# Expert weights carried in the dispatched rows: rows weighted and tested in the expert stages, two rows summed on GpSimd in the combines

**Profile.** One profiled execution on the slowest core, in us unless ns is written; L12 is line 12 of the kernel. 1 busy time (PEld: TensorE's weight loads), 2 busy tenths in 40 slices (PEclk: granted clock), 3 DMA queues, 4 the chain that ended last, 5 costly groups with the idle time before them and its releaser, 6 DMA issues. The chain is left out here.

```text
span 3134.7 us, 68405 instructions
## 1 busy us (share of the span) xinstructions
PE 2539.9 (81%) x19578; PEld 2059.6 (66%) x19578; DVE 2240.2 (71%) x6587; ACT 1728.4 (55%) x5002; POOL 873.0 (28%) x863
## 2 busy tenths in 40 slices
PE   5899995995476990669999999799996888759992
PEld 4677774995475890547777877466663555559992
DVE  5777774665786567568888886699995888745555
ACT  2343333664574552646666564577774787636663
POOL 0233333665154340500100011000001244534442
PEclk9899997998687995779999999899998999869996
DMA  5111112333421221400000000000001000012225
GB/s 202 51 54 59 56 44 62 86 86 109 154 73 59 58 61 60 162 18 1 1 0 0 0 1 1 30 28 20 20 20 63 12 27 26 30 54 61 61 64 179
DMA packets 142561, 168.73 MB, mean 54 GB/s; under 512 B 19920, under 2 KB 118224, under 8 KB 141776
## 3 DMA queue, kind: packets, MB, share of 16 engines
q1 hardware_dynamic: 116688, 118.67, 12.3%
q0 software_dynamic: 21504, 44.74, 4.2%
q10 hardware_dynamic: 4224, 3.59, 0.4%
HBM read 115.87 MB, written 51.05 MB: 53 GB/s over the span
## 5 line engine op out<-in xcount | busy, mean ns | idle before, releaser
L1220 POOL DMA_INDIRECT y_rows<-ffn_e_rows_out,ffn_e_scatter_at x352 | 339.5, 965 | 380.8 <-DVE ffn_e_rows_out L1248 215.2
L1362 PE MATMUL bank<-ffn_e_xT,ffn_e_mine 128*128 128x128 f32 x3360 | 436.5, 277 | 2.2 <-ACT ffn_e_xT L1294 1.4
L1362 PEld LDWEIGHTS bank<-ffn_e_xT,ffn_e_mine 128*128 128x128 f32 x3360 | 407.2, 194 | 3.4 <-ACT ffn_e_xT L1294 2.2
L744 POOL DMA_INDIRECT sorted_rows<-ffn_rows,ffn_slot x320 | 315.2, 985 | 280.9 <-issue 268.3
L1296 ACT ACTIVATE ffn_e_mine<-constants 128x512 f32 (+1 forms) x352 | 250.2, 712 | 112.7 <-issue 65.1
L1268 DVE TENSOR_TENSOR ffn_e_hid<-ffn_e_act,bank 128x256 f32<-128x256 f32 (+1 forms) x280 | 136.0, 486 | 220.3 <-ACT ffn_e_act L1322 181.8
L1372 PE MATMUL bank<-ffn_e_mine,ffn_e_hid 128*128 128x128 f32 x1968 | 278.1, 276 | 2.7 <-DVE ffn_e_hid L1272 2.3
L2701 ACT ACTIVATE gnn_prob<-bank,gnn_low 128x256 f32<-128x256 f32 x512 | 203.1, 500 | 107.6 <-DVE gnn_low L2615 107.6
L1372 PEld LDWEIGHTS bank<-ffn_e_mine,ffn_e_hid 128*128 128x128 f32 x1968 | 247.5, 192 | 5.7 <-DVE ffn_e_hid L1272 5.3
L1322 ACT ACTIVATE ffn_e_act<-bank 128x256 f32<-128x256 f32 (+1 forms) x280 | 120.6, 431 | 104.4 <-PE bank L1362 102.6
L2615 DVE TENSOR_REDUCE gnn_low<-bank 128x2 f32<-128x512 f32 x256 | 158.8, 682 | 24.0 <-PE bank L2800 21.1
(11 more groups left out here) (509 smaller groups left out, 6409.1 us busy)
## 6 DMA issues: line engine op xcount, KB each, us to landing
g_adj<-in_adjT SPq DMA_DIRECT2D x48, 512.0 KB, 3.9
ffn_e_rows_in<-sorted_rows SPq DMA_DIRECT2D x346, 66.0 KB
ffn_c_y<-y_rows SPq DMA_DIRECT2D x80, 256.0 KB, 3.1
g_adj_rows<-in_adj SPq DMA_DIRECT2D x16, 512.0 KB, 4.2
gnn_adj<-in_adjT SPq DMA_DIRECT2D x16, 512.0 KB, 3.9
constants<-in_ffn SPq DMA_DIRECT2D x1, 6281.0 KB, 22.4
y_rows<-ffn_e_rows_out,ffn_e_scatter_at POOLq DMA_INDIRECT x352, 2.2
constants<-in_ffn SPq DMA_DIRECT2D x1, 5204.0 KB, 15.5
```

The costliest lines, as they stand in the source:

```text
L744: eng.indirect_dma_start(c.sorted_rows, bass.IndirectOffsetOnAxis(r.slot[par][:, k, j:j + 1], 0), r.rows[par][:, j, :], None).then_inc(r.d ...
L1220: g.indirect_dma_start(c.y_rows, bass.IndirectOffsetOnAxis(scatter_at[par][:, k:k + 1], 0), rows_out[par][:, k, :], None).then_inc(scatter ...
L1362: ins = pe.matmul(chunk(part, ch), chunk(weights[:, i * HALF:(i + 1) * HALF], ch), x, start=True, stop=True)
```

**Old kernel.**

| | before |
|---|---|
| time, median of 3 runs | 3139.16 us |
| the profiled execution's own time | 3136.47 us |
| its span | 3134.7 us |
| TensorE busy in the span | 2539.9 us (81%) |
| VectorE busy | 2240.2 us (71%) |
| ScalarE busy | 1728.4 us (55%) |
| GpSimd busy | 873.0 us (28%) |
| first / second / last layer's combine, about | 764 to 812 / 1191 to 1262 / 3091 to 3132 us of the span |

**Reference program.**

```python
# first layer (the last one is alike, with 1e-09 in the denominator)
top_probs, top_idx = jax.lax.top_k(probs, 2)
top_probs = top_probs / jnp.sum(top_probs, axis=-1, keepdims=True)
hidden = jax.nn.silu(h1) * h2
y = sum over the two experts of top_probs * (hidden @ w3[expert])
# second layer
kept = pos < C
hmid = jax.nn.relu(jnp.einsum('ecd,edf->ecf', buf, w1) + b1[:, None, :])
ybuf = jnp.einsum('ecf,efd->ecd', hmid, w2) + b2[:, None, :]
y_tok = ybuf[idx, pos_g] * (prb * kept)[:, None]
y = jnp.nan_to_num(y_tok, nan=0.0, posinf=10000.0, neginf=-10000.0)
# all
x = x + y
```

**Change tried.** The router no longer keeps gates per token in SBUF. It writes the inverse of the gates' sum and the second gate's exponential into the two free columns of the row, and the dispatch waits for them. The expert stage works out each row's weight (`share`) from these columns, with one more operation in the second layer and two in the others. In the gated stages the multiplication by it takes the place of VectorE's copy out of PSUM. In the second layer VectorE adds the bias, ScalarE multiplies by the weight, and VectorE makes the test for values that are not finite, spread over two quads. In the combines GpSimd adds a token's two rows; the weights and the test are gone from them, and ScalarE has nothing left there. A power of 64 columns on GpSimd moves from the first combine to the start of the first expert stage.

```diff
 vector_gates:
-            v.reciprocal(self.pair[:], self.pair[:]).then_inc(self.pair_inv, 1)
-            v.wait_ge(self.pair_inv, now)
-            v.tensor_scalar(r.gate[0][:, at], self.pair[:], 1.0, None, ALU.mult)
-            v.tensor_tensor(r.gate[1][:, at], self.second[:], self.pair[:], ALU.mult).then_inc(self.routed, 1)
+            v.reciprocal(row[:, :, INVERSE], self.pair[:]).then_inc(self.routed, 1)
 pool_dispatch:
+        g.wait_ge(self.routed, done)
 moe_experts, GpSimd:
+                if name == "ffn0":
+                    g.tensor_scalar(c.norm[:], c.norm[:], 1e-6, None, ALU.add).then_inc(degrees_ready, 1)
+                    g.wait_ge(degrees_ready, 1)
+                    g.tensor_tensor(c.norm[:], c.norm[:], c.minus_half[:], ALU.pow)
 moe_experts, VectorE, set_targets:
+                    if m.top > 1:
+                        v.scalar_tensor_tensor(share[par][:], other[:], 0.5, rows_in[par][:, :, SECOND], ALU.is_lt, ALU.max).then_inc(larger, 1)
+                        v.wait_ge(larger, now)
+                        v.tensor_tensor(share[par][:], share[par][:], rows_in[par][:, :, INVERSE], ALU.mult)
+                    else:
+                        v.tensor_scalar(share[par][:], rows_in[par][:, :, INVERSE], 1.0, None, ALU.mult)
 results (gated stages):
-                        ins = v.tensor_copy(rows_out[par][:], y)
+                    v.tensor_tensor(rows_out[par][:], y, share[par][:, :, None].broadcast_to([P, Q, D]), ALU.mult).then_inc(y_ready, 1)
+                def biased_rows(q, par):
...
+                    for k in range(Q):
+                        ins = v.tensor_tensor(biased[:, k:k + 1, :], y[:, k:k + 1, :], b2[:, ds(experts[k], 1), :], ALU.add)
+                    ins.then_inc(biased_ready, 1)
+                def tests(q, par):
+                    wait_past(v, scattered[par], 8 * Q * (q - par))
+                    v.wait_ge(targets_set, q + 1)
+                    v.tensor_scalar(scatter_at[par][:], targets[:, ds(q * Q, Q)], 0.0, None, ALU.add)
+                    v.wait_ge(weighted, q + 1)
+                    v.tensor_scalar(lowest[:], biased[:], -FLT_MAX, -1e4, ALU.is_lt, ALU.mult)
+                    v.tensor_scalar(rows_out[par][:], biased[:], FLT_MAX, 1e4, ALU.is_gt, ALU.mult)
+                    v.tensor_scalar(finite[:], biased[:], 0.0, 0.0, ALU.mult, ALU.is_equal).then_inc(tested, 1)
+                def replaced(q, par):
+                    v.wait_ge(tested, q * 2 + 1)
+                    then(v, v.tensor_tensor(rows_out[par][:], rows_out[par][:], lowest[:], ALU.add), tested, q * 2 + 2)
+                    hold(v, c)
+                    v.copy_predicated(rows_out[par][:], finite[:].bitcast(I32), biased[:]).then_inc(y_ready, 1)
 quad of the second layer:
+                            if k == 1 and two:
+                                tests(q - 2, par)
+                            if k == 2:
+                                set_targets(q, par)
+                            if k == 3:
+                                if two:
+                                    replaced(q - 2, par)
+                                if not first:
+                                    biased_rows(q - 1, 1 - par)
 moe_experts, ScalarE, at k == 0 of the second layer's quads:
+                def weigh(q, par):
+                    a.wait_ge(biased_ready, q + 1)
+                    for k in range(Q):
+                        ins = a.activation(biased[:, k, :], biased[:, k, :], ACT.Copy, scale=share[par][:, k:k + 1])
+                    ins.then_inc(weighted, 1)
 moe_experts, TensorE, second_product:
-                        wait_past(pe, y_ready, q - 1)
+                        wait_past(pe, y_ready if m.gated else biased_ready, q - 1)
 moe_combine, GpSimd:
                 c.clear_last(g)
-                if name == "ffn0":
...
+                for t in range(TURNS if m.top > 1 else 0):
+                    par = t % DEEP
+                    g.wait_ge(loaded[par], 16 * m.top * (t // DEEP + 1))
+                    g.tensor_tensor(y[par][0][:], y[par][0][:], y[par][1][:], ALU.add).then_inc(summed, 1)
 moe_combine, VectorE:
-                        v.tensor_scalar(instead[:], acc[:], FLT_MAX, 1e4, ALU.is_gt, ALU.mult)
-                        v.tensor_scalar(lowest[:], acc[:], -FLT_MAX, -1e4, ALU.is_lt, ALU.mult)
-                        v.tensor_scalar(finite[:], acc[:], 0.0, 0.0, ALU.mult, ALU.is_equal).then_inc(nan_fix, 1)
-                        v.wait_ge(nan_fix, t * 3 + 1)
-                        then(v, v.tensor_tensor(instead[:], instead[:], lowest[:], ALU.add), nan_fix, t * 3 + 2)
-                        hold(v, c)
-                        then(v, v.copy_predicated(instead[:], finite[:].bitcast(I32), acc[:]), nan_fix, t * 3 + 3)
-                        for k in range(TT):
-                            ins = v.scalar_tensor_tensor(acc[:, k, :], y[par][1][:, k, :], r.gate[1][:, ds(t * TT + k, 1)],
-                                                         acc[:, k, :], ALU.mult, ALU.add)
                     then(v, v.tensor_tensor(c.X[:, rows_, :], c.X[:, rows_, :], acc[:], ALU.add), used, t + 1)
 moe_combine, ScalarE (the whole block goes):
-                        ins = a.activation(y[par][0][:, k, :], y[par][0][:, k, :], ACT.Copy, scale=r.gate[0][:, ds(t * TT + k, 1)])
```

More of the change, by code:

```diff
@@ L475, in turn @@
                     if not first:
-                        route.vector_gates(v, t - 1, before)
+                        route.vector_gates(v, t - 1, 1 - par, before)
                     if first:
@@ L549, in turn @@
                     if not first:
-                        route.scalar_exp(a, t - 1)
+                        route.scalar_exp(a, t - 1, 1 - par)
                     a.wait_ge(r_ps, t + 1)
@@ L558, in _ @@
                 route.scalar_hT(a, TURNS - 1)
-                route.scalar_exp(a, TURNS - 1)
+                route.scalar_exp(a, TURNS - 1, 1)
             @block.tensor
@@ L694 @@
 ROW = D + 4
+TOKEN, FIRST, INVERSE, SECOND = range(D, ROW)
 REGION = 2 * TOKENS
@@ L725, in sb @@
         return ctx.enter_context(nc.sbuf_tensor(f"{name}_{n}", shape, dt))
-    r.gate = [sb(f"gate{k}", [P, TILES]) for k in range(m.top)]
     r.used = sb("used", [P, m.count])
@@ L781, in __init__ @@
         self.chosen = sb("chosen", [P, TT, E], BF16)[:] if m.top > 1 else self.hot[:, 0, :, :]
-        self.key, self.second, self.second_no, self.den, self.pair = (sb(n, [P, TT]) for n in "key second second_no den pair".split())
+        self.key, self.second_no, self.den, self.pair = (sb(n, [P, TT]) for n in "key second_no den pair".split())
         self.by_expert = sb("by_expert", [P, E])
@@ L896, in vector_chosen, with vector_gates @@
         v.tensor_reduce(self.by_expert[:], self.chosen.rearrange("p k e -> p e k"), AX.X, ALU.add).then_inc(self.counted, 1)
-    def vector_gates(self, v, t, now):
-        m, r = self.m, self.r
-        at = ds(t * TT, TT)
+    def vector_gates(self, v, t, par, now):
+        m, row = self.m, self.h[par]
         v.wait_ge(self.exp_ready, now)
@@ L905, in vector_gates @@
         if m.top > 1:
-            v.tensor_scalar(self.pair[:], self.second[:], 1.0, None, ALU.add).then_inc(self.pair_sum, 1)
+            v.tensor_scalar(self.pair[:], row[:, :, SECOND], 1.0, None, ALU.add).then_inc(self.pair_sum, 1)
             v.wait_ge(self.pair_sum, now)
@@ L982, in scalar_hT, with scalar_exp @@
             a.activation(self.hT[:], self.rows_bank[:], ACT.Copy).then_inc(self.hT_ready, 1)
-    def scalar_exp(self, a, t):
+    def scalar_exp(self, a, t, par):
         m = self.m
@@ L992, in scalar_exp @@
             wait_past(a, self.routed, t)
-            ins = a.activation(self.second[:], self.key[:], ACT.Exp)
+            ins = a.activation(self.h[par][:, :, SECOND], self.key[:], ACT.Exp)
         ins.then_inc(self.exp_ready, 1)
@@ L1156, in moe_experts @@
         scatter_at = [sb(f"scatter_at{i}", [P, Q], U32) for i in range(2)]
-        targets, other = sb("targets", [P, m.tiles]), sb("other", [P, Q])
+        targets, other, token = sb("targets", [P, m.tiles]), sb("other", [P, Q]), sb("token", [P, Q])
+        share = [sb(f"share{i}", [P, Q]) for i in range(2)]
+        if m.capacity:
+            finite, lowest, biased = (sb(n, [P, Q, D]) for n in ("finite", "lowest", "biased"))
+            tested = sem("tested")
+        biased_ready, weighted, larger = (sem(n) for n in ("biased_ready", "weighted", "larger"))
         xT = [sb(f"xT{i}", [P, Q * P]) for i in range(2)]
@@ L1232, in set_targets @@
                     now = counted(v, q + 1)
-                    v.tensor_tensor(other[:], rows_in[par][:, :, D + 1], r.tile_order[:, at], ALU.not_equal).then_inc(other_ready, 1)
+                    v.tensor_tensor(other[:], rows_in[par][:, :, FIRST], r.tile_order[:, at], ALU.not_equal).then_inc(other_ready, 1)
+                    wait_past(v, y_ready if m.gated else weighted, q - 1)
                     v.wait_ge(other_ready, now)
```

(84 more changed lines are left out.)

29 lines of the change are left out of this document (9 added, 20 removed).

**Predicted.** It took VectorE to pace the second combine and TensorE the second layer's experts, with VectorE's idle time there partly free. Sum: -40 - 11 - 1 + 18 + 3 + 2 - 2 = -31 us, so 3108 us, range 3092 to 3127.

**After the run.** New time over old: 1.0032, so close to no change.

The kernel became a little slower, by 0.32%: 3149.05 us (median, 3143.79 to 3152.94) against 3138.31 us, a ratio of 1.0032 with a 95% interval of 1.0024 to 1.0041. The profiled execution took 3150.7 us, with a span of 3148.9 us.

The account below looks back on a forecast made before the run.

Parts of the forecast that it names:

- The step that failed: Second layer's experts: VectorE's idle time takes in 1.8 us a group of the returning test; about 1 us doesn't fit, +18 us.
- The forecast's rival: Second layer's experts: in-order VectorE delays second products over 3 us a group, +54 us for 18, about 3144 us; slower: 0.05.
- The shorter gates: Routers' gate work, made shorter by the change: claimed to give back perhaps 2 us.
- The combines: Stages combining the experts' rows: second layer's 40 us off, first's some 11 us off with loads then limiting, last's 1 us off.
- The gated experts: Gated expert stages: two small operations a group go into idle time, 2 us on.

Follow-up runs that it names:

- the release later still: The changed kernel with only ScalarE's weighting and the first test operations moved later in the second layer's expert stage, rows still released at the third tile: 3190.2 us.

**Why the prediction was wrong.**

The forecast was 3108 us, 31 us faster; measured were 3149.05 us, 11 us slower.

**Main cause: the work that left the second combine was paid for once more, nearly one for one, in the second layer's expert stage, where VectorE had no time to spare.** The combine became 44.3 us shorter and the expert stage 42.6 us longer, with 43.7 us more of VectorE's work in it. With the row buffers released at the first tile of each quad (four tiles of 128 rows) again, and ScalarE's weighting moved behind its copies, the kernel took 3150.55 us; with the test for values that are not finite left out as well, 3114.35 us. So there the test alone costs the kernel 36 us, 34 of them in this stage.

**The step that failed** is the one that let VectorE take about 1.8 us a quad into "the 32.2 us of idle time in front of its weight copies", so that only 1 us of 2.8 was left to pay, 18 us in all. The added work was sized well: 43.7 us, 2.4 us a quad. But that idle time was no slack. Each quad begins with VectorE's queue loading the numbers of the experts, two loads of 0.30 us with the register operations behind them, some 2 us in all; the trace counts this as idle, and in the kernel before it names TensorE as its end. The idle time before a quad's first copy is the same in both kernels, 1.5 and 2.0 us in turn, and 36.1 us in all are still in front of these copies after the change, while TensorE waits. A third fewer of these loads, with no other operation added or taken away, brought 14.5 us (3150.55 to 3136.09 us), 10.5 of them in this stage. The stage before was thus near two limits at once: TensorE was busy 144.1 of 166.6 us, and VectorE had 96.8 us of work, 5.4 us a quad, and some 2 us of fetches in a quad of about 8.2 us. The forecast saw the first alone.

**A second limit of the same length was overlooked.** The change also moves the reading of the row buffers from the quad's first tile to its third, and with it the start of the next loads. In the kernel before this alone, with no work added, made the stage 204.1 us long and the kernel 3177.2 us. Lifting it alone in the changed kernel brought only 3 us (3146.02 us), because VectorE's pace stood behind it. So either limit by itself holds the stage at some 205 us (204.1 with the late release alone, 205.2 with the added work alone), and undoing only one of them gives little back.

The forecast's rival was a VectorE that holds up the second products by 3 us a quad, with 54 us on for 18 and a kernel of 3144 us. It named the right engine, and its time came near by luck: the stage lost 42.6 us, the routers' 20 us that it left out made up for the rest, and in the changed kernel the second products wait 0.8 us in all. TensorE waits for rows there, 44.4 us; only with the rows released early does it wait for VectorE in front of the second products, 18.2 us.

**The shorter gates**, counted at -2 us, went with +12.3 us in the second layer's graph phase and +8.4 us in the stretch with the attention phase. The dispatch, GpSimd's scatter of the normalised rows, now waits for the row's weight. GpSimd issues it ahead of the next turn's inverse deviation (a turn is 512 tokens), on which VectorE's and ScalarE's next rows depend, so a later dispatch makes the whole turn longer: by 0.7 us in the second layer's graph phase (11.4 against 10.7 us) and by 0.5 us in the attention phase (20.65 against 20.15 us). In the attention phase it is the four gate operations put in front of the finding of the rows' places: the trace names the places as what the dispatch waits for. With the gates of these two layers not carried, and so their weights left out, the kernel took 3136.06 us, 13.0 us less, and both turns were back. The stretch with the attention phase gave back 5.0 of its 8.4 us; where the other 3.4 went stays open.

**The combines** became shorter by 44.3 us for 40, by 8.2 for 11 and by 3.3 for 1. The mechanism held in the second and the last; in the first the loads were to be the limit and were not: its DMA engines were 66% busy at 211 GB/s, and VectorE worked almost without a break from its first addition to the end, with these additions slowed from 0.69 to 1.22 us beside GpSimd's. **The gated experts** took 6.4 and 0.4 us more instead of 2 together. In the first layer TensorE's wait for rows grew from 16.9 to 21.8 us, with two operations now ahead of the one that releases the buffer; that this is the cause was argued from the traces and not tried. The last layer has the same two operations, and its wait stayed (9.5 and 9.4 us).

**What to carry to other kernels.**

Before work is moved into an engine's idle time, look at what that engine's own queue does there: if fetches, register operations or issue fill it, as here, an added microsecond costs nearly one. When an operation is put ahead of another in an in-order queue, follow what the later one releases, here a row buffer and a dispatch: each closed a loop over several engines, and its delay was paid every turn. After one limit is lifted without gain, look for a second of the same length before the first is called harmless.

**What the runs showed of the hardware that was not expected.**

VectorE's addition of 128x512 into `X` took 0.69 us in the first combine before. Groups by line of the kernel after, first combine, where GpSimd adds beside it:

```profile
L1473 POOL TENSOR_TENSOR ffn_c_y<-ffn_c_y 128x512 f32<-128x512 f32 x16 | 21.3, 1339 | 19.8 <-issue 10.0 <-DMA ffn_c_y<-y_rows 9.7
L1502 DVE TENSOR_TENSOR X<-X,ffn_c_y 128x512 f32<-128x512 f32 x16 | 19.4, 1215 | 19.5 <-POOL ffn_c_y L1473 19.5
```

VectorE's took 1.22 us in the mean there, and 0.68 us in the second combine, where GpSimd has nothing to do. The Trainium skill, "SBUF — State Buffer", section "Who interferes with whom", says that a VectorE instruction with two inputs in SBUF contends with a GpSimd instruction that reads SBUF, and that the order of issue decides which of them blocks. The trace agrees: an addition of VectorE that started at 799.56 us, 0.06 us after one of GpSimd's, took 1.75 us.

TensorE's granted clock in the second layer's expert stage, a mean of spells at its two levels of 1.2 and 2.4 GHz, was 0.94 of full speed before, 0.92 in the changed kernel, 0.90 with the rows released late in the kernel before (a stage of 204.1 us), and 0.82 with the release later still (245.2 us). TensorE's wait for rows in them was 6.7, 44.4, 39.0 and 55.6 us: the longest wait goes with the lowest clock, but 44.4 us go with a higher clock than 39.0 us, so the wait alone doesn't set it; what does stays open.
